# Early passes of a graph kernel unrolled and taken in three parts, with equal column sums and paired projections

### Which function is being tuned?

```python
def _L0(x, adj, W):                      # 2 hops, W (2, 128, 64)
    for k in range(2):
        agg = adj @ x
        x = jnp.tanh(jnp.concatenate([agg, x], axis=1) @ W[k])
    return x
def _L1(t, x, A):
    Ax = A @ x
    outer = 0.01 * jnp.sum(x * Ax, axis=1, keepdims=True)
    return 1.0 - 0.1 * x - outer
def _L2(input, adj, weight, bias):
    support = input @ weight
    mask = (adj != 0).astype(support.dtype)
    rank = jnp.cumsum(mask, axis=1)
    deg = rank[:, -1:]
    k = jnp.minimum(deg, 100.0)
    pos = rank - (deg - k)
    w = mask * jnp.where(pos > 0, 0.5 ** (k - pos), 0.0)
    return w @ support + bias
def _layer(x, H, ...):                   # of _L3, twice
    structural = norm(x @ W, axis=1)
    Q, V = x @ Wq + bq, x @ Wv + bv
    edge_feat = H.T @ V                                   # "edge"
    att = jax.nn.softmax(Q @ edge_feat.T * scale * H, axis=1)   # "att"
    importance = 0.5 * structural + 0.5 * att.mean(axis=0)
    comp_mask = softmax(importance) >= th_comp
    x_comp = x * comp_mask[:, None]
    xn = x_comp / norm(x_comp)
    edge_scores = softmax((xn @ xn.T) * H, axis=1)        # "cos"
    H_pruned = H * ((edge_scores >= th_edge) & comp_mask[:, None])
    ...
    agg = H_pruned.T * dv_isqrt[None, :] @ (x_final @ W)  # "down"
    msg = dv_isqrt[:, None] * (H_pruned @ (agg * de_inv[:, None]))   # "up"
    return relu(msg @ Theta)

x = _layernorm(x + _L0(x, adj, L0_gnn_W))                 # x (3327, 64), adj (3327, 3327)
x = _layernorm(x + _L1(L1_gnn_t, x, adj))                 # "ode"
x = _layernorm(x + _L2(x, adj, L2_gnn_weight, L2_gnn_bias))   # "decay"
x = _layernorm(x + _L3(x, ..., adj))
```

### Which lines change?

The three early passes are written out in full, take their stationary operand from `xw` or `cur` itself, and have ten slots (two more, in `query` and `pairs`). Their rows go in the order of three parts (8, 8 and 10 blocks), each pass's last block finishes its columns part by part, and evacuation, fold, tanh, layer norm, drift and decay's support go by part; for ode's end a part of this stands between the first steps of decay. Decay's half blocks have four places where they had eight. The column sums of att and cos are cut into eight equal pieces of 416 columns (before: six of 384 and two of 512). The projections onto both partition halves (query, hats) are issued in alternation for the two halves, each to banks of its own. Edge has seven slots where it had five, and six of edge0's blocks are loaded between those of decay1. Several multiplications with the identity become transposes, and decay's bias is added when PSUM is evacuated.

```diff
-EARLY_RING = 8
+EARLY_RING = 10
...
-ROW_CHUNKS = [(h * HALF + 3 * P * c, (3 + c // 3) * P) for h in range(2) for c in range(4)]
+SUM_COLS = NP // 8
+SUM_CHUNKS = [(r * 2 * SUM_COLS + h * SUM_COLS, r, h) for h in range(2) for r in range(4)]
+MID = HB // 2
...
-LATE_SLOTS = 6
+LATE_SLOTS = 8
+HALF_HOMES = (7, 4)
+HALF_RING = 2 * len(HALF_HOMES)
...
+EARLY_ORDER = {"hop0": EDGE_ORDER, "hop1": EDGE_ORDER[::-1], "ode": EDGE_ORDER}
+
+PART_ORDER = {"hop0": (2, 1, 0), "hop1": (0, 1, 2), "ode": (2, 1, 0)}
+EARLY_AT = {0: 7, 1: 6, 2: 4}
...
-HOMES = {"edge": (0, 1, 2, 3, 5), "att": (0, 1, 2, 3), "cos": (0, 1, 2, 3), "down": range(LATE_SLOTS),
-         "up": range(LATE_SLOTS)}
+HOMES = {"edge": (0, 1, 2, 3, 5, 6, 7), "att": (0, 1, 2, 3), "cos": (0, 1, 2, 3), "down": range(6),
+         "up": range(6)}
...
+        early_slots = slots + [arena[:, NB * NP // 4 - i * NP:NB * NP // 4 - (i - 1) * NP] for i in range(1, 5)]
+        early_slots += [query, pairs[:, HALF:HALF + NP]]
+        decay_rows = pairs[:, HALF + NP:HALF + NP + 2 * P]
+
+        half_slots = [early_slots[s][:, i * HALF:(i + 1) * HALF] for s in HALF_HOMES for i in range(2)]
...
-            def stream(name, source):
-                ring = ring_of(name)
-                down_rows = name in DESCENDING
-
-                def load(k, i):
-                    n = BASE[name] + k
-
-                    row = i * (-ring * P) + (NB - 1 - k) * P if down_rows else i * (ring * P) + k * P
-                    row = row if isinstance(row, int) else sp.snap(row)
-
-
-                    used = n + 1 + EARLY_RING - ring
-                    sp.wait_ge(block_done, i * ring + used)
+                sp.dma_start(rowt[:, 0:D], rows).then_inc(late_loaded, 16)
+                sp.dma_start(rowt[:, D:D + 2], bq).then_inc(late_loaded, 16)
+                sp.dma_start(decay_rows, decay_consts).then_inc(late_loaded, 16)
+
+            def early_stream(name):
+                for k in range(EARLY_RING if name in RESIDENT else 0, NB):
+                    row = EARLY_ORDER[name][k]
+                    if name == "hop0" and k == 2:
+                        early_constants()
+
+                    sp.wait_ge(block_done, BASE[name] + k + 1)
                     slot, loaded, _ = place_of(name, k)
-                    sp.dma_start(slot[:, :], source[bass.ds(row, P), :]).then_inc(loaded, 16)
-                if name == "hop0":
-
-                    for k in range(NB % ring):
-                        load(k, 0)
-                    early_constants()
-                    with sp.Fori(0, NB // ring) as i:
-                        for k in range(NB % ring, NB % ring + ring):
-                            load(k, i)
-                    late_constants()
-                    return
-                if name not in RESIDENT:
-                    each_block(sp, load, ring)
-                    return
-
-                head = NB % ring
-                for k in range(head):
-                    load(ring + k, 0)
-                with sp.Fori(0, NB // ring - 1) as i:
-                    for k in range(head, head + ring):
-                        load(ring + k, i)
+                    sp.dma_start(slot[:, :], adj_t[row * P:(row + 1) * P, :]).then_inc(loaded, 16)
 
             def decay_stream(q, ks):
                 for k in ks:
                     n = q * NB + k
-                    free = last_early_use(RING + n // 2) if n < EARLY_RING else BASE["decay0"] + n - EARLY_RING
+                    free = last_early_use(HALF_HOMES[n // 2]) if n < HALF_RING else BASE["decay0"] + n - HALF_RING
                     sp.wait_ge(block_done, EARLY_RING + free + 1)
                     dst, loaded, _ = place_of(f"decay{q}", k)
                     src = halves(adj_t[(NB - 1 - k) * P:(NB - k) * P, :])[:, :, q * QUART:(q + 1) * QUART]
@@ -486,6 +466,9 @@
                     if free is None or not first <= k < last:
                         continue
                     sp.wait_ge(block_done, EARLY_RING + free)
+                    if name == "edge1" and home > 5 and k < 8:
+
+                        sp.wait_ge(turned_psum, NB)
                     if name == "edge0" and home == 5:
 
                         sp.wait_ge(decay_used, 4 + 2 * NB)
@@ -499,16 +482,19 @@
                     slot, loaded, _ = place_of(name, k)
                     sp.dma_start(slot[:, :], source[row * P:(row + 1) * P, :]).then_inc(loaded, 16)
 
-            stream("hop0", adj_t)
-            stream("hop1", adj_t)
-            stream("ode", adj_t)
+            early_stream("hop0")
+            late_constants()
+            early_stream("hop1")
+            early_stream("ode")
             decay_stream(0, range(NB))
-            decay_stream(1, range(HB))
-
-            late_stream("edge0", adj, last=RING)
-            decay_stream(1, range(HB, NB))
+            ahead = 6
+            for j in range(ahead):
+
+                decay_stream(1, range(NB)[4 * j:4 * j + 4])
+                late_stream("edge0", adj, first=j, last=j + 1)
...
-            def feed(name, source):
-
-                for k in range(NB):
-                    at = place(NB - 1 - k if name in DESCENDING else k) * D
-
-                    pool.wait_ge(block_done, BASE[name] + k + EARLY_RING - 1)
-                    pool.tensor_copy(stat[:, k % 2 * D:(k % 2 + 1) * D], source[:, at:at + D]).then_inc(stat_ready, 1)
...
-            def aggregate(name, between=None):
-
-                ring = ring_of(name)
-
-                def step(k, i):
-                    slot = landed(pe, name, k, i)
-                    pe.wait_ge(stat_ready, i * ring + (stats_before[name] + k + 1))
-                    s = stat[:, k % 2 * D:(k % 2 + 1) * D]
-                    for o, w in HALF_CHUNKS:
+            def aggregate(name, k, source):
+
+                slot = landed(pe, name, k)
+                at = place(EARLY_ORDER[name][k]) * D
+                last_block = k == NB - 1
+                for c in PART_ORDER[name]:
+                    for o, w in HALF_CHUNKS[c:c + 1 + c // 2]:
                         for h in range(2):
-                            last = mm(ps[h * D:(h + 1) * D, o:o + w], s, slot[:, h * HALF + o:h * HALF + o + w],
-                                      start=k == 0)
-                    last.then_inc(block_done, 1)
-                if between is None:
-                    each_block(pe, step, ring)
-                    return
-                first = 10
-                for k in range(first):
-                    step(k, 0)
-                    between(k)
-                with pe.Fori(0, (NB - first) // ring) as i:
-                    for k in range(first, first + ring):
-                        step(k, i)
+                            last = mm(ps[h * D:(h + 1) * D, o:o + w], source[:, at:at + D],
+                                      slot[:, h * HALF + o:h * HALF + o + w], start=k == 0)
+                    if last_block and c != PART_ORDER[name][2]:
+                        last.then_inc(agg_part, 1)
+                last.then_inc(block_done, 1)
...
-            def fold(e, right, first=4, also=None):
-
-                pe.wait_ge(evac_act, e + 1)
-                pe.wait_ge(evac_dve, e + 1)
-                return to_nodes(agg_f, right, first, also)
-
-            def to_nodes(left, right, first, also=None):
+            def early_fold(n, c, right):
+
+                pe.wait_ge(early_cols[c], n + 1)
+                for i, b in enumerate(range(HB)[CHUNKS[c]]):
+                    o = early_psum(c)[:, i * P:(i + 1) * P]
+                    last = mm(o, agg_f[:, b * P:(b + 1) * P], W[right + "_agg"], stop=False)
+                    last = mm(o, xt[:, b * P:(b + 1) * P], W[right + "_self"], start=False)
+                last.then_inc(folded, 1)
...
-            def on_both_partition_halves(left, right, h, first):
-
-                for o, w in HALF_CHUNKS:
-                    last = mm(bank(first, w, o), left[h * D:(h + 1) * D, :], right[h * D:(h + 1) * D, o:o + w])
+            def on_both_partition_halves(left, right, n):
+
+                for o, w in QUART_CHUNKS:
+                    for h in range(2):
+                        last = mm(bank(4 + 2 * h, w, o), left[h * D:(h + 1) * D, :],
+                                  right[h * D:(h + 1) * D, n * QUART + o:n * QUART + o + w])
...
+            pe.wait_ge(consts_made, 5)
+            for k in range(NB):
+                if k == 0:
+                    pe.wait_ge(x_loaded, 16)
+                aggregate("hop0", k, xw)
                 if k == 5:
                     pe.wait_ge(const_loaded, 2 * 16)
                     to_features(xw[:, :], 4).then_inc(xt_psum, 1)
-            aggregate("hop0", between=hop0_features)
             pe.wait_ge(xt_act, 1)
             pe.wait_ge(xt_dve, 1)
-            fold(0, W["w0_agg"], also=W["w0_self"]).then_inc(folded, 1)
-
-            def hop1_features(k):
-                if k == 2:
-                    features_round(1, first=4)
```

(318 more changed lines are left out.)

198 lines of the change are left out of this document (91 added, 107 removed).

### What does the profiler show before the change?

How to read it: one execution, slowest core, us unless ns; L and a number is a source line. 1 busy time by engine, 2 the same in 40 slices (tenths; PEclk the granted TensorE clock), 3 DMA queues, 4 the chain that set the end, 5 groups by cost and what they waited for, 6 DMA issues and landing times.

```text
span 1848.4 us, 22578 instructions
## 1 busy us (share of the span) xinstructions
PE 1576.3 (85%) x9501; PEld 641.1 (35%) x9501; DVE 1192.0 (64%) x1643; ACT 678.8 (37%) x497; POOL 28.8 (2%) x96
## 2 busy tenths in 40 slices
PE   6789596699999999887778799999998777787895
PEld 2243242334444333322223344443333222232442
DVE  0000301777622687899998889223887999989897
ACT  0000100233311566577760133013665777710332
POOL 0000000000000000000000000000000000000000
PEclk9999899799999999988889999999999888899998
DMA  9959399489599999255659999999994555589994
GB/s 404 426 240 428 166 378 417 154 292 359 194 415 382 391 347 352 107 200 211 221 186 420 426 412 426 403 427 390 356 353 152 204 209 216 195 345 427 425 425 179
DMA packets 61183, 585.07 MB, mean 317 GB/s; under 512 B 6176, under 2 KB 6560, under 8 KB 20896
## 3 DMA queue, kind: packets, MB, share of 16 engines
q1 hardware_dynamic: 61088, 583.71, 79.5%
HBM read 581.99 MB, written 1.70 MB: 316 GB/s over the span
## 4 chain that ended last, share of the span: by engine, by line
PE 52%; DVE 26%; DMA 18%; ACT 3%; issue 1%; DVEq 0%; POOL 0%; SPq 0%; ACTq 0%
PE ps L583 49%; DMA slot<-adj_t 11%; DVE pairs L1275 10%; DVE slot L1418 8%; DMA slot<-adj 7%; PE ps L907 1%; DVE slot L1460 1%; DVE slot L1446 1%; ACT pairs L1047 1%; PE ps L635 1%; DVE hats L1460 0%; DVE negmax L1286 0%; ACT arena L1065 0%; ACT hats L1084 0%; DVE cur L1465 0%
## 5 line engine op out<-in xcount | busy, mean ns | idle before, releaser
L1275 DVE CUSTOM_DVE_ANT_1 pairs<-ps,slot 128x832 f32<-128x832 f32 x352 | 345.8, 1020 | 39.2 <-PE ps L583 26.6
L1047 ACT ACTIVATE pairs<-pairs,negmax 128x3327 f32<-128x3327 f32 x88 | 270.1, 3069 | 83.4 <-DVE negmax L1286 83.4
L583 PE MATMUL ps<-hats 64*128 64x416 f32 x832 | 217.6, 628 | 90.6 <-DVE max L1275 89.0
L583 PE MATMUL ps<-slot,cur 128*64 128x512 f32 (+1 forms) x1152 | 213.5, 516 | 25.9 <-DVE slot L1446 19.5
L1418 DVE SCALAR_TENSOR_TENSOR slot<-pairs,cut,slot 128x3327 f32<-128x3327 f32 x52 | 191.1, 3676 | 0.1
L1065 ACT ACTIVATE arena<-pairs,cut 128x3328 fp8e4<-128x3328 f32 x52 | 159.7, 3072 | 85.1 <-DVE cut L1410 85.1
L583 PE MATMUL ps<-slot,stat 128*64 128x512 f32 (+1 forms) x672 | 130.3, 539 | 44.5 <-DMA slot<-adj_t 28.7
L583 PE MATMUL ps<-arena 64*128 64x416 f32 x832 | 162.9, 526 | 0.4 <-DVE max L1275 0.4
L583 PEld LDWEIGHTS ps<-hats 64*128 64x128 f32 x832 | 74.5, 208 | 233.0 <-DVE max L1275 186.1
L1113 DVE COPY pairs<-ps 128x640 f32<-128x640 f32 x3 | 2.5, 824 | 232.4 <-PE ps L583 232.4
L583 PEld LDWEIGHTS ps<-slot,cur 128*64 128x64 f32 x1152 | 77.4, 137 | 158.7 <-issue 123.7
(11 more groups left out here) (181 smaller groups left out, 1550.9 us busy)
## 6 DMA issues: line engine op xcount, KB each, us to landing
slot<-adj SPq DMA_DIRECT2D x173, 1664.0 KB, 9.2
slot<-adj_t SPq DMA_DIRECT2D x70, 1664.0 KB, 15.8
arena<-adj_t SPq DMA_DIRECT2D x28, 1664.0 KB, 22.8
arena<-adj_t SPq DMA_DIRECT2D x52, 832.0 KB, 5.8
pairs<-adj SPq DMA_DIRECT2D x19, 1664.0 KB, 13.6
hats<-adj SPq DMA_DIRECT2D x8, 1664.0 KB, 14.9
hats<-adj_t SPq DMA_DIRECT2D x8, 1664.0 KB, 13.6
pairs<-adj_t SPq DMA_DIRECT2D x8, 1664.0 KB, 13.1
```

What stands on the lines that cost most here:

```text
L583: return pe.matmul(o, l, r, start=start, stop=stop, skip_group_check=True)
L1047: act.activation(bufs[b][:, 0:N], bufs[b][:, 0:N], ACT.Exp, bias=negmax[:, b:b + 1], accum_out=rowsum[:, b:b + 1]).then_inc(exp_done, 1)
L1275: dve.tensor_tensor_reduce(out=pieces3(bufs[k % len(bufs)], c), in0=pieces_psum(piece_place(name, k, c)[0]), in1=pieces3(slot_of(name, k), ...
```

### What were the times without the change?

| what | us |
|---|---|
| median of 3 runs | 1849.03 (1848.09 to 1849.7) |
| profiled execution | 1850.18, span 1848.4 |
| TensorE busy | 1576.3 (85%) |
| VectorE busy | 1192.0 (64%) |
| ScalarE busy | 678.8 (37%) |
| GpSimd busy | 28.8 (2%) |
| DMA, mean over the span | 317 GB/s |

### Faster or slower?

Change in run time: -3.5%.

The changed kernel took 1784.04 us (1783.51 to 1785.73) against 1849.37 us for the kernel before: 65.3 us less, ratio 0.9649, 95% interval 0.9632 to 0.9665. The profiled executions' spans are 1782.4 and 1848.4 us, 66.0 apart.

A forecast was written before the change was run, and what follows sets the result against it. Early passes were taken as alternating DMA and TensorE with serial gaps, att as TensorE-bound, cos as VectorE-bound. Gains 7 + 12 + 5 + 12 + 15 + 11 + 3 = 65 us, less 5, gave 1789 us, range 1774 to 1805.

The forecast's parts named there:

- Two more resident blocks per pass: Hop1 and ode: 16 loads with ten resident blocks, TensorE's 79 us the bound; 7 us off up to hop1's end, 5 in ode.
- Hop1's gap closes by 12 us: Hop1's end to ode's start, 21 us: first part's tanh and norm need roughly 9, others hide behind its blocks; 12 less.
- The support in parts takes 12 us net off the way into decay: Ode's end to decay's steady run, 34.5 us: first part needs 15 to 16, some work moves into decay's steps; 12 net.
- decay's four places and the edge loads give 5 back: Decay: four places and edge loads between its own, nearly filling the DMA engines, cost 5 us.
- The column sums are set by the longest strip: Att, period set by TensorE: 832 instead of 1023 columns saves about 0.32 us per row, 15 us over two iterations.
- Cos gains nothing: Cos: bound by VectorE, so no gain.
- The query and hat projections halve: Edge, 6.5 us each: partition halves run at once as alternated; 6.5 us per iteration, 13 in all, 11 counted.
- hop1's earlier start: Ahead of hop1: by part, it can start some 5 us earlier, within the 7 us up to hop1's end.
- the transposes: Transposes, place not given: give 3 us.
- The rival: Decay: edge loads and halved ring starve every step, moved VectorE work stalls it, att gains nothing; about 1855 us; slower 0.01.

### Why was the prediction right on the whole, and where its terms were off?

The prediction was 1789 us, range 1774 to 1805; measured 1784.04 us. The main cause of the gain is in the three early passes and the gaps around them, 42.8 of the 66.0 us between the two traces when decay ends: two fewer loads per pass and the overlaps across the gaps, each worth over 17 us when taken back alone. The equal column sums are worth 11.3 us and the paired projections 10.1, taken back alone.

- *Two more resident blocks per pass take loads off hop1 and ode, which end on loads.* Right: with eight slots instead of ten and nothing else changed the kernel took 1801.68 us, 17.6 more than 1784.04, and both passes ended on a load. The term was mis-sized. I had TensorE's bound at 26 x 3.03 = 79 us per pass and so counted 7 us up to hop1's end (its earlier start included) and 5 in ode; measured were 12.3 (207.88 to about 195.6) and 10.2 (84.6 to 74.4). The 3.03 us is how long one block's records last, and the next block starts before they end: in steady hop1 64 records, four blocks, repeat every 11.18 us, 2.80 each, so the bound is 73 us and not 79. Hop1 reached it; ode with ten slots still ends on a load.
- *Hop1's gap closes by 12 us, since ode starts on the first part of the layer norm.* The gap went from 21.1 to 9.4 us, 11.7 less. With ode made to wait for all three parts it started 7.55 us later, so that much is shown. The other 4 us were not tested by themselves.
- *TensorE's clock.* I did not count it. Before, TensorE idled 13.8 us ahead of ode, and ode's first four blocks took 13.94 us at a granted clock of 0.82 (229 to 243 us); after, it did matmuls on zeros up to the last 0.85 us, and the four blocks took 11.39 at 1.00 (205 to 217 us). These values are means between the two levels, 0.5 (1.2 GHz) and 1 (2.4 GHz). That is 2.5 us at ode's start. With eight slots ode takes 79.4 us from the start of its first block to that of its last, against 81.6 in the kernel before, which has eight slots too, and 71.4 after: two more slots took 8.0 of ode's 10.2 us, which leaves 2.2 for the clock. The matmuls on zeros were not tested by themselves. The Trainium skill (TensorE: Matmul & The Clock Gate, section "Why this matters for your kernels") advises against idle gaps between bursts of matmuls because the rate drops after them; the trace agrees, with the 13.94 against 11.39 us.
- *The support in parts takes 12 us net off the way into decay, and decay's four places and the edge loads give 5 back.* Both halves of this step were off, and nearly cancelled: predicted 7 net, measured 8.5. That the two errors cancel is luck. From ode's end to decay's first full step it took 19.6 us and not the 15 to 16 counted on: 15.8 sooner than before (35.4). Then 7.3 were given back, since decay took 162.6 us from there to its end against 155.4 before, while VectorE did the moved work in the first steps. With that work put ahead of decay again decay took 154.9 us, and started 12.7 us later, 5.0 us longer in all. The 5 us for four places and crowded DMA engines do not exist. Without the six edge loads in decay it took the same 162.63 us from its first full step to its end. The DMA engines were occupied (share 1.02 from 400 to 450 us, 0.86 without those loads), and VectorE waited for three loads, 1.7 us in all; TensorE was busy 49.46 of 50 us all the same.
- *The column sums are set by the longest strip, 0.32 us per att row.* Right in size: the sums went from 1.90 to 1.58 us, VectorE's wait from 0.70 to 0.38, and each att from 136.08 to 129.11 us. With the old sums alone put back both atts were at 136.08 again, and the kernel took 1795.30 us. 15 was forecast; the two att stretches give 13.9 and the whole kernel 11.3.
- *Cos gains nothing, since VectorE sets its pace.* Right: from VectorE's first to its last masked row of cos0 it took 197.9 us before and 198.8 after, some 7.96 us a row in both, with VectorE busy 95.5 and 95.7 of 100 us and TensorE 78.7 and 76.1.
- *The query and hat projections halve because the two partition halves are issued in alternation.* Right in size (11 counted, 10.1 measured with the old grouping put back), wrong in its reason. Issued one half after the other in the same group, the kernel took 1784.12 us, the same. What counts is that both halves' work stands in one group: 832 columns on each half of the array's rows take 1.60 us, 1664 on one half 2.99. The Trainium skill (TensorE: Matmul & The Clock Gate, section "Why this matters for your kernels") says that matmuls with a short contraction run concurrently when they lie in distinct row groups; the 1.60 against 2.99 us agree.

The four changes put back one at a time (eight slots 17.6, both overlaps 17.4, old sums 11.3, projections apart 10.1) add up to 56.4 of 65.3 us. Of the rest, 5.5 us is hop1's earlier start, read from the traces and not tested by itself; the transposes, counted with 3 us, were not tested either. Edge0's 7.2 us are the projections' 5.6 and 1.6 of others, no more than edge0 differs between traces of nearly the same code. The rival, that decay starves on four places and crowded loads and VectorE's moved work stalls it, was put at 1855 us; its own terms, 70 us more and 15 for att on top of 1789, add up to 1874. The runs refute its first two conditions: decay took 162.63 us with and without the edge loads, and with four places, the edge loads and the moved work put ahead of it, 154.9 us against 155.4 before. The third, the moved work, is real but cost 7 us and not tens.

### What carries over to other kernels?

When two resources are close (here a load more cost 4.0 us and a block 2.8 us of TensorE, with some blocks resident), take an engine's price per block from the distance between starts, not from the duration of its records: here that moved the bound by 6 us per pass. Closing a serial gap can pay more than its length when TensorE idles in it: 7.55 us of gap brought 1.7 us more in the pass behind it. Work moved beside a stream can be paid partly back there: 15.8 us saved became 8.5. The float32 matmuls with 64 rows of contraction took half the time with both halves of the array in one group; their order in it did not matter.

### What did the runs show of the hardware that was not expected?

- The order of the projections within a group (one half of the rows first, or alternating) changed nothing: 1.60 us in both.
- Four matmul records took 1.91 us shortly after TensorE had idled 4.71 us, and 1.02 after 1.63 us of idle; two matmuls on zeros stood between the idle and the four in both.
- With the same code and the same short idles before (1.27 and 0.62 us), two blocks of edge0 took 5.81 us in one trace and 7.50 in another, at a granted clock of 1.00 and 0.83. Edge0 took 100.4 us in the one and 102.1 in the other, so a single trace's stretch is no better than about 2 us there.
